# Rotary embedding folded into the weights: two TensorE folds replaced by one VectorE map on the queries' weights

## The diff under test

The scores use only products of a rotated query and a rotated key. With both rotations written as matrices, q'·k' = q·(Rq^T Rk)·k; here the product of the two is a symmetric 2x2 map on each pair of columns. So it is applied to the queries' weights alone, and the keys' weights stay as they are. Wq, Wk and Wv are laid out transposed and by chunk on the host. Wk is only split, from the loaded tile. Wq is turned by four VectorE instructions before ScalarE may split it. The second pair of Wv buffers goes, and wv events move to the first rounds of chunks 2 and 4. The constant loads move behind x; ScalarE's first instruction touches a one-column tile. ("wk", c) and ("wq", c) become one event each, at rounds 5 and 7 (before: two each, rounds 1, 3, 6 and 8).

```diff
 def rope_tables():
...
-    for c in range(NC):
-        for k, s in enumerate((1.0, 0.125)):
-            rot[c, k, o, o] = s * cos[c * 128 + o]
-            rot[c, k, o ^ 1, o] = s * sin[c * 128 + o]
...
+    own = np.stack([ca * ca + sb * sb, sa * sa + cb * cb], axis=1).reshape(-1)
+    other = np.repeat(sb * cb - sa * ca, 2)
+    return np.stack([own, other]) * 0.125
...
-    out = [("wk", 0, 0), ("wk", 0, 1)] + [("x", 0, i) for i in range(4)]
+    out = [("wk", 0, 0)] + [("x", 0, i) for i in range(4)]
...
-            out += [("wk", 1, 0), ("wk", 1, 1), ("wq", 1, 0), ("wq", 1, 1), ("wv", 1, 0), ("wv", 1, 1)]
+            out += [("wk", 1, 0), ("wq", 1, 0), ("wv", 1, 0), ("wv", 1, 1)]
...
-            if c < NC - 2 and i in (1, 3, 6, 8):
-                h = (1, 3, 6, 8).index(i)
-                side.append((("wk", "wq")[h // 2], c + 2, h % 2))
-            if c in (1, 3) and i in (2, 5):
-                side.append(("wv", (c + 3) // 2, i // 5))
+            if c in (2, 4) and i < 2:
+                side.insert(0, ("wv", c // 2 + 1, i))
+            if c < NC - 2 and i in (5, 7):
+                side.append((("wk", "wq")[i // 7], c + 2, 0))
...
-            for i in range(4):
-                kc = 4 * h + i
-                ins = e.matmul(po_[:, i * 128:(i + 1) * 128], raw[n % 2][:, kc * 128:(kc + 1) * 128],
-                               rot[c % 2][:, k * 128:(k + 1) * 128], start=True, stop=True)
-            ins.then_inc(s_pj, 1)
...
     @block.scalar
...
-        e.wait_ge(s_const, 96)
+        e.wait_ge(s_init, 1)
+        ident_act(warm[:], ones[:, 0:1])
...
+                if kind == "wv" and ev[1] >= 1 and ev[2] == 0:
+                    e.wait_ge(s_pj, PJ["V", ev[1] - 1, 19] + 1)
+                if kind == "wq":
+                    e.wait_ge(s_turn, 4 * ev[1] + 4)
+                else:
+                    e.wait_ge(s_raw[n % 2], 16 * (n // 2 + 1))
+                ident_act(hi, src).then_inc(s_whi, 1)
...
     @block.vector
...
+        def turn_wq(ev):
...
+            r4, t4 = [a.rearrange("p (k o two) -> p k o two", k=8, two=2) for a in (r, turn[:])]
+            r3 = r.rearrange("p (k o) -> p k o", k=8)
...
+            own = g[:, 0:128].unsqueeze(1).broadcast_to([128, 8, 128])
+            other = g[:, 128:256].rearrange("p (o two) -> p o two", two=2)
+            e.wait_ge(s_raw[n % 2], 16 * (n // 2 + 1))
+            e.wait_ge(s_rope[c % 2], 16 * (c // 2 + 1))
+            for i in range(2):
+                e.tensor_tensor(t4[:, :, :, i], r4[:, :, :, 1 - i],
+                                other[:, :, i].unsqueeze(1).broadcast_to([128, 8, 64]),
+                                op=ALU.mult).then_inc(s_turn, 1)
+            e.wait_ge(s_turn, 4 * c + 2)
+            e.tensor_tensor(r3, r3, own, op=ALU.mult).then_inc(s_turn, 1)
+            e.wait_ge(s_turn, 4 * c + 3)
+            e.tensor_tensor(r, r, turn[:], op=ALU.add).then_inc(s_turn, 1)
...
+            elif kind in ("wk", "wq", "wv"):
+                src, hi, lo = weight_places(ev)
+                if ev == ("wq", 0, 0):
+                    query_bias()
+                if kind == "wq":
+                    turn_wq(ev)
+                e.wait_ge(s_whi, RAW.index(ev) + 1)
+                sub(lo, src, hi).then_inc(s_wlo, 1)
...
     @block.sync
...
-        load_rot(0)
         load_raw(0)
-        for dst, src in ((ident, ident_c), (mask, mask_c), (killb, killb_in), (ceps, ceps_c),
-                         (cs, cs_c), (bcol, bqk)):
+        load_x(0)
+        for dst, src in ((cs, cs_c), (bcol, bqk), (ceps, ceps_c)):
+            e.dma_start(out=dst[:], in_=src).then_inc(s_small, 16)
+        load_raw(1)
+        load_rope(0)
+        load_x(1)
+        for dst, src in ((ident, ident_c), (mask, mask_c), (killb, killb_in)):
             e.dma_start(out=dst[:], in_=src).then_inc(s_const, 16)
-        load_x(0)
-        load_raw(1)
-        load_x(1)
-        load_rot(1)
+        load_rope(1)
         load_wf(0)
         load_wf(1)
```

More of the change, by code:

```diff
@@ L32, in rope_tables @@
     freqs = np.arange(H, dtype=np.float64)[:, None] * inv[None, :]
[L33 to L37, removed]
-    for c in range(NC):
-        for k, s in enumerate((1.0, 0.125)):
-            rot[c, k, o, o] = s * cos[c * 128 + o]
-            rot[c, k, o ^ 1, o] = s * sin[c * 128 + o]
-    cs = np.stack([cos.reshape(NC, 128).T, sin.reshape(NC, 128).T])
-    return rot.astype(np.float32), cs.astype(np.float32)
+    emb = np.concatenate([freqs, freqs], axis=-1).reshape(-1, 2)
+    ca, sa = np.cos(emb[:, 0]), np.sin(emb[:, 0])
+    cb, sb = np.cos(emb[:, 1]), np.sin(emb[:, 1])
+    own = np.stack([ca * ca + sb * sb, sa * sa + cb * cb], axis=1).reshape(-1)
+    other = np.repeat(sb * cb - sa * ca, 2)
+    return np.stack([own, other]) * 0.125
 def step_of(s):
@@ L87, in attention_order @@
         if i == 1:
-            out += [("wq", 0, 0), ("wq", 0, 1)]
+            out.append(("wq", 0, 0))
         if i >= 1:
@@ L135 @@
 ORDER = attention_order()
-CHUNKS = ("wk", "wq", "K", "Q", "V", "wt")
+CHUNKS = ("K", "Q", "V", "wt")
 PJ = {ev: n for n, ev in enumerate([e for e in ORDER if e[0] in CHUNKS])}
@@ L140 @@
 NEARLY = len([ev for ev in ORDER[:ORDER.index(("S", 0))] if ev[0] in CHUNKS])
-RAW = [ev for ev in ORDER if ev[0] == "wv" or (ev[0] in ("wk", "wq") and ev[2] == 1)]
+RAW = [ev for ev in ORDER if ev[0] in ("wk", "wq", "wv")]
 MASKS = {}
@@ L156, in build_nc @@
     xq = dram("xq", [NT * T, D])
-    wk, wq, wvt, wot, wf = [dram(n, [D, D]) for n in ("wk", "wq", "wvt", "wot", "wf")]
-    bqk = dram("bqk", [128, 5 * 8])
+    wk, wq, wot, wf = [dram(n, [D, D]) for n in ("wk", "wq", "wot", "wf")]
+    wvt = dram("wvt", [4 * 128, 8 * 256])
+    bqk = dram("bqk", [128, 4 * 8])
     bo, bf = dram("bo", [1, D]), dram("bf", [1, D])
@@ L163, in build_nc @@
     ctx_scr = [dram("ctx_scr_" + s, [128, 8 * NT * T], BF16, "Internal") for s in ("hi", "lo")]
[L165 to L170, removed]
+    rope = rope_tables()
+    rope_c = nc.inline_tensor(np.ascontiguousarray(
+        rope.reshape(2, NC, 128).transpose(1, 0, 2).reshape(1, NC * 256).astype(np.float32)),
+        "rope_c").ap()
+    cs_c = nc.inline_tensor(np.ascontiguousarray(np.concatenate(
+        [r.reshape(NC, 128).T for r in rope], axis=1).astype(np.float32)), "cs_c").ap()
     ident_c = nc.inline_tensor(np.eye(128, dtype=np.float32), "ident_c").ap()
@@ L204, in build_nc @@
     xl = enter(A, "xl", [128, 8 * TOK], BF16)
-    kqw, vw = [None, None], [None, None]
+    kqw = [None, None]
     def weights(i):
@@ L209, in weights @@
                   for n in ("k", "q")]
-        vw[i] = [enter(A, f"wv_{s}{i}", [128, 8 * 256], BF16) for s in ("hi", "lo")]
     weights(0)
+    vw = [enter(A, f"wv_{s}", [128, 8 * 256], BF16) for s in ("hi", "lo")]
+    turn = enter(A, "turn", [128, D])
+    wfst = [[enter(A, f"wfst_{s}{i}", [128, 512], BF16) for s in ("hi", "lo")] for i in range(2)]
     early = []
@@ L218, in build_nc @@
     ph = [enter(A, f"ph{i}", [128, 1024], BF16) for i in range(NPB)]
[L219 to L222, removed]
     pl = [enter(A, f"pl{i}", [128, 1024], BF16) for i in range(NPB)]
@@ L243, in build_nc @@
     cst = [[enter(A, f"cst_{s}{i}", [128, 256], BF16) for s in ("hi", "lo")] for i in range(2)]
-    rot = [enter(A, f"rot{i}", [128, 256]) for i in range(2)]
+    rope_sb = [enter(A, f"rope{i}", [128, 256]) for i in range(2)]
     mask = enter(A, "mask", [128, 256])
     ones = enter(A, "ones", [128, 64], BF16)
[L247 to L250, removed]
+    cs = enter(A, "cs", [128, 16])
+    bcol = enter(A, "bcol", [128, 32])
+    brot = enter(A, "brot", [128, 8])
+    btmp = enter(A, "btmp", [128, 8])
+    warm = enter(A, "warm", [128, 1])
     wfs = [enter(A, f"wfs{i}", [128, 48]) for i in range(2)]
@@ L305, in build_nc @@
     s_raw = [sem(f"raw_in{i}") for i in range(2)]
-    s_rot = [sem(f"rot_in{i}") for i in range(2)]
+    s_rope = [sem(f"rope_in{i}") for i in range(2)]
+    s_small = sem("small_consts_in")
     s_wfr = [sem(f"wfraw_in{i}") for i in range(2)]
@@ L325, in build_nc @@
     s_hi = sem("chunk_hi")
-    s_wvhi = sem("wv_hi_done")
+    s_whi = sem("weights_hi")
     s_phi = sem("probs_hi")
@@ L337, in build_nc @@
     s_lo = sem("chunk_lo")
-    s_wvlo = sem("wv_lo_done")
+    s_wlo = sem("weights_lo")
+    s_turn = sem("wq_turned")
     s_bias = sem("bias_step")
@@ L386, in bank_free, with weights_ready @@
             return bank_of(n)
[L388 to L396, removed]
-            for i in range(4):
-                kc = 4 * h + i
-                ins = e.matmul(po_[:, i * 128:(i + 1) * 128], raw[n % 2][:, kc * 128:(kc + 1) * 128],
-                               rot[c % 2][:, k * 128:(k + 1) * 128], start=True, stop=True)
-            ins.then_inc(s_pj, 1)
+        def weights_ready(ev):
+            n = RAW.index(ev) + 1
+            if n > w_seen[0]:
+                e.wait_ge(s_wlo, n)
+                w_seen[0] = n
+        w_seen = [0]
         x_seen = [0]
@@ L414, in project_kq @@
```

(124 more changed lines are left out.)

## What the kernel has to compute

```python
def _rope_headaxis(x):               # the angle depends on head and column
    ...
    x2 = jnp.stack([-x[..., 1::2], x[..., 0::2]], axis=-1).reshape(x.shape)
    return x * cos + x2 * sin
q = (x @ Wq.T + bq).reshape(b, s, h, d)
k = (x @ Wk.T + bk).reshape(b, s, h, d)
v = (x @ Wv.T + bv).reshape(b, s, h, d)
q = _rope_headaxis(q) / jnp.sqrt(jnp.float32(d))
k = _rope_headaxis(k)
...
scores = jnp.einsum('bcxhd,bcyhd->bhcxy', qc, k3)
...
probs = jax.nn.softmax(scores, axis=-1)
ctx = jnp.einsum('bhcxy,bcyhd->bcxhd', probs, v3).reshape(b, s, e)
return ctx @ Wo.T + bo
# then: layernorm(x + attention), a quantized 1024x1024 layer, layernorm again
```

## Baseline

| | before |
|---|---|
| time, median of 3 runs | 1482.66 us (1482.12 to 1485.39) |
| the profiled execution's own time | 1482.49 us |
| its span, slowest core | 1480.9 us (cores 1475.0 to 1480.9) |
| granted TensorE clock, cores | 0.962 to 0.964 |
| TensorE busy (page, part 1) | 1318.7 us, 89% |
| VectorE busy | 753.0 us, 51% |
| ScalarE busy | 708.3 us, 48% |
| GpSimd busy | 325.1 us, 22% |

### One profiled run, no edit

One profiled execution on the slowest core, in us unless ns is written; L12 is line 12 of the kernel. 1 busy time (PEld: TensorE's weight loads), 2 busy tenths in 40 slices (PEclk: granted clock), 3 DMA queues, 4 the chain that ended last, 5 costly groups with the idle time before them and its releaser, 6 DMA issues.

```text
span 1480.9 us, 30501 instructions; the slowest of 8 cores (1475.0 to 1480.9 us)
## 1 busy us (share of the span) xinstructions
PE 1318.7 (89%) x11904; PEld 831.6 (56%) x11904; DVE 753.0 (51%) x1044; ACT 708.3 (48%) x1046; POOL 325.1 (22%) x260
## 2 busy tenths in 40 slices
PE   3876799999999999999999999965668989999976
PEld 2554567767757767667766766654423444444432
DVE  2577744334433334443333434445466767686771
ACT  2322155455555555555555556677423443434342
POOL 0134321212211212212122112232322313131210
PEclk8999899999999999999999999999789999999988
DMA  8242220001000001010000000035420221201001
GB/s 259 96 125 58 65 76 26 9 30 41 23 30 23 9 30 40 23 30 8 26 27 9 12 9 12 13 115 181 129 75 29 72 86 57 81 34 43 29 15 43
DMA packets 74735, 77.72 MB, mean 52 GB/s; under 512 B 21600, under 2 KB 59744, under 8 KB 74336
## 3 DMA queue, kind: packets, MB, share of 16 engines
q1 hardware_dynamic: 74592, 75.76, 17.0%
HBM read 54.77 MB, written 20.97 MB: 51 GB/s over the span
## 4 chain that ended last, share of the span: by engine, by line
PE 57%; DVE 16%; issue 10%; ACT 9%; POOL 4%; SPq 1%; DMA 1%; DVEq 1%; ACTq 0%; POOLq 0%
PE pv L495 10%; PE pj L422 8%; PE pj L423 8%; PE pj L424 8%; PE sps L468 6%; PE pj L437 3%; PE pj L439 3%; PE pj L438 3%; DVE eq L877 3%; POOL pf L938 2%; PE pj L399 2%; ACT pf L658 1%; PE pff L566 1%; PE pff L567 1%; PE pff L568 1%
## 5 line engine op out<-in xcount | busy, mean ns | idle before, releaser
L742 DVE TENSOR_TENSOR pl<-pf,ph 128x1024 bf16<-128x1024 f32 x160 | 202.6, 1283 | 274.1 <-ACT ph L614 272.0
L938 POOL TENSOR_TENSOR pf<-pf,mask 128x256 f32<-128x256 f32 (+1 forms) x192 | 186.3, 992 | 680.2 <-ACT pf L658 680.2
L614 ACT ACTIVATE ph<-pf 128x1024 bf16<-128x1024 f32 x160 | 165.6, 1054 | 84.0 <-POOL pf L938 83.9
L658 ACT ACTIVATE pf<-sps,killb 128x1024 f32<-128x1024 f32 (+2 forms) x232 | 179.6, 846 | 2.3 <-PE sps L468 2.0
L437 PE MATMUL pj<-wv_hi,xh 128*128 128x256 bf16 x528 | 144.8, 274 | 0.0
L438 PE MATMUL pj<-wv_lo,xh 128*128 128x256 bf16 x528 | 144.5, 274 | 0.0
L439 PE MATMUL pj<-wv_hi,xl 128*128 128x256 bf16 x528 | 144.5, 274 | 0.0
L566 PE MATMUL pff<-wf_hi,xth 128*128 128x512 bf16 x256 | 100.7, 393 | 39.8 <-DVE xtl L890 36.0
L495 PE MATMUL pv<-ph,va 128*64 128x256 bf16 (+1 forms) x1152 | 105.7, 263 | 31.6 <-DVE pl L742 23.2
L422 PE MATMUL pj<-xh,wk_hi 128*128 128x512 bf16 x296 | 113.1, 382 | 2.0 <-DVE xl L742 2.0
L423 PE MATMUL pj<-xl,wk_hi 128*128 128x512 bf16 x296 | 112.6, 380 | 0.0
(11 more groups left out here) (153 smaller groups left out, 2519.2 us busy)
## 6 DMA issues: line engine op xcount, KB each, us to landing
xst<-xt SPq DMA_DIRECT2D x20, 512.0 KB, 8.9
xr<-xq SPq DMA_DIRECT2D x16, 512.0 KB, 4.6
out<-ot SPq DMA_DIRECT2D x16, 512.0 KB, 2.8
raw<-wk SPq DMA_DIRECT2D x8, 512.0 KB, 3.5
raw<-wvt SPq DMA_DIRECT2D x8, 512.0 KB, 4.8
wfraw<-wf SPq DMA_DIRECT2D x16, 256.0 KB, 3.4
raw<-wq SPq DMA_DIRECT2D x8, 512.0 KB, 3.7
ctx_scr_hi<-cst_hi SPq DMA_DIRECT2D x64, 64.0 KB, 1.5
```

The lines of the kernel that those rows point to most:

```text
L614: return e.activation(dst, src, AF.Identity, bias=bias, scale=1.0)
L658: ins = e.activation(dst[:, :, p0:p0 + n], src[:, :, p0:p0 + n], AF.Exp, bias=killb[:, key:key + 1], scale=1.0)
L742: sub = lambda o, a, b: e.tensor_tensor(o, a, b, op=ALU.subtract)
L938: ins = e.tensor_tensor(p, p, m, op=ALU.mult)
```

## Forecast, written ahead of the run

TensorE was taken to bound the rounds of chunks 0 to 5, with VectorE work nearly free. 1482.7 - 19 (steady chunks) - 6 (start) + 3 (prologue) gave about 1460 us, range 1448 to 1472.

## On the chip

The edit saved 0.67% of the run time.

| | before | after |
|---|---|---|
| time, median | 1482.66 us | 1475.22 us (fastest 1471.26) |
| ratio to before, 95% interval | | 0.9933 [0.9914, 0.9952] |
| span of the profiled execution, slowest core | 1480.9 us | 1471.2 us (own time 1473.09 us; cores 1463.2 to 1471.2) |
| TensorE busy | 1318.7 us | 1293.2 us |
| VectorE busy | 753.0 us | 780.6 us |

(Some executions had one die at a lower clock and a longer time; ratios leave them out.)

The account below looks back on a forecast made before the run.

Parts of the forecast that it names:

- Steady chunks: Rounds of chunks 0 to 5: removing the folds saves 25 us of TensorE, less 6 us lost, 19 us net.
- The share of the turn: Chunks 0 to 5: turning Wq on VectorE loses 1 us of TensorE time per chunk, 6 us in all.
- The price of the products: Chunks 0 to 5: the folds take 4.22 us of TensorE per chunk, 25 us over six chunks.
- The start: First key projection begins around 10 us instead of 16.67, without constants, fold and table load ahead: 6 us off.
- Wq of chunk 0: Prologue: a turn of 4 us in VectorE's queue, amid its quantizing chain, costs perhaps 3 us.
- The price of the four instructions: Turn of Wq on VectorE: two half-width instructions of about 0.69 us, two full-width of twice that, some 4.1 us per chunk.
- The prologue's end: Ahead of the first exponentials: folds go, but ScalarE sits through turn and Wv loads; called even.
- phase B: All that follows the attention: untouched by the change, no time gained or lost.
- The strongest opposite outcome: Turn delays exponentials 4 to 5 us per chunk, Wv reloads 5 us each: near 1490 us; chance of slower 0.05.

## Review

### Why the prediction was wrong: the prologue

The forecast was 1460 us, with 1448 to 1472 as the range; measured were 1475.22. The direction held, the size did not: 7.4 us faster, not 22. The main cause lies at the end of the prologue, the stretch in which chunk 0 is made ready. There ScalarE stood 5.28 us for VectorE's turn of Wq (the four instructions that apply the 2x2 map) and 7.84 us for the load of a half of Wv, before it could begin the first exponential, which came 15.7 us later than in the kernel before. With Wv's two events moved behind the first exponentials it came 8.3 us earlier, and the kernel took 1464.5 to 1465.4 us.

**Steady chunks, right.** The claim was that TensorE bounds these chunks, so that taking the two rotation products off it gives time (25 us), and that VectorE's turn of Wq would cost only 1 us per chunk, 19 us net. The chunk interval fell from 115.9 to 112.3 us, 21.6 us from the first exponential to the end of chunk 5. The share of the turn was put too high: with the turn cut to one column pair in these chunks the interval stayed at 112.3 us and the ratio to before was 0.9937 against 0.9933. The price of the products was a little too high as well. Their busy time, 4.22 us per chunk, adds up four bursts of eight records, and the end of each burst is counted while the next matmul runs already. In the trace of before eight records took 1.06 us of busy time, but the next burst began 0.89 us after the first:

```profile
188.05 1.06 PE L399 MATMUL pj<-rot,raw 128*128 128x128 f32 x8
188.94 2.84 PE L399 MATMUL sps<-rot,raw 128*128 128x128 f32 x24
```

At 0.111 us a record, an estimate from these two rows, 32 of them hold TensorE 3.56 us, close to the 3.6 us that the interval lost.

**The start, wrong.** Forecast were 6 us off, because the first key projection would no longer wait for constants, a product and a table load. It did start 5.7 us earlier (11.01 us). But the next thing TensorE needs is the second half of chunk 0's Wv, whose load stood behind two blocks of x, constants and more: it was split from 29.65 us on, where before had 31.09, and the value projections were read 0.5 us earlier, not 6. With that one load put ahead of the second block of x the kernel took 1464.02 us.

**Wq of chunk 0, too small by more than half.** A turn of 4 us in VectorE's queue was to cost 3 us in the prologue. TensorE's wait for Wq went from 3.6 to 13.5 us, and the first query projection came 7.4 us later than before, 7.9 on top of the value projections' -0.5. The price of the four instructions was right, 4.0 us from 59.20 to 63.16 us. Left out was that they came in series with everything else: VectorE only reached them when it had split the key projection (56.8 us) and had spent 2.3 us on the queries' bias, and behind the turn came a split of 1,024 columns on ScalarE and on VectorE, 2.4 us, where the products had been split in halves of 512 while TensorE went on. With Wq turned in VectorE's idle time ahead of the value projections, the kernel took 1463.95 us. Of the loss, 3.0 us are made good by the first scores, which are only 4.4 us late: ahead of them four bursts of chunk 1's products (3.90 us busy) are gone.

**The prologue's end, the main cause.** The forecast was that the products go here, that ScalarE must sit through the turn and the Wv loads ahead of the first exponentials, and that the two are even. They were not: the first scores were 4.4 us late, the first exponential 15.7. ScalarE takes its program in order, and it stood 5.28 us for the turn of chunk 1's Wq and 7.84 us for a half of Wv that is needed only two rounds later. One wait led to the other: the load could be issued only once the turned Wq had been split from the same float32 tile, and then took 7.7 us to land (issued at about 205.5 us). In the kernel before this tile was free as soon as TensorE had read it. The page "PSUM — Partial Sum Buffer" of the Trainium skill, section "Engine vs sequencer instructions", says that the queues of ScalarE, VectorE and GpSimd are strictly first in, first out; the trace agrees: the exponential, whose scores were there by 200.6 us, began at 214.21, only behind the last weight split. With the two Wv events moved behind the first exponentials the ratio was 0.9879, not 0.9933, and the exponential came at 205.92 us.

The 11.3 us that were lost between first scores and first exponential are ScalarE's waits and order, not TensorE's clock: in that stretch after, ScalarE reads only loaded tiles and what VectorE made of them. On the eight cores the stretch took 3.8 to 6.9 us before and 12.9 to 16.4 after, so the slowest core's loss is at the upper end. TensorE's granted clock was 0.95 from 190 to 325 us, against 1.00 before (1.00 is the higher of its two levels, 2.4 GHz); with the Wv events moved it was still 0.96, so this stall is not shown to be its cause. What the clock cost can be read from two cores of the kernel after: in the 20 us behind the first exponential one had a clock of 0.74 and the other 1.00, and from there to the end of chunk 0 they took 121.3 and 119.2 us. An estimate from these is 2 us.

**The sum.** Forecast: -19 (steady), -6 (start), +3 (Wq of chunk 0), 0 (prologue's end), 0 (phase B, all that follows the attention). Measured by events: -21.6, -0.5, +7.9, and +8.3 from there to the first exponential (a gain of 3.0, then a loss of 11.3); the last chunks +-0, phase B -3.7. So the step that failed is the prologue: it was put at -3 us and measured +15.7. Of these 18.7 us its end makes 8.3, the start 5.5 and chunk 0's Wq 4.9. The three moves told above in one kernel gave 1454.76 and 1456.93 us, 26 to 28 us below before, so this time was there to be had.

The strongest opposite outcome named was that the turn holds the exponentials in every chunk by 4 to 5 us and that the single Wv buffer costs 5 us at each of three reloads. Its terms add up to 47 to 55 us with 8 turns, not to the 35 to 50 given. Of it, the turn's hold cost time only ahead of the first exponential, and one reload was dear, in another way: what it had to wait for was the float32 tile that it lands in, not the Wv buffer. In chunks 1 to 4 the interval is 112.3 us, with a reload (2 and 4) and without.

**Left open.** From the last context store to the end, in phase B (output projection, layernorm and the quantized layer), which the change does not touch, the eight cores took 411.5 to 412.6 us after, and 414.5 to 416.1 before. The profile shows the same waits there; on the slowest core before, two stretches had a clock of 0.91 and 0.96 where after had 1.00. Why was not looked for. So 3.7 of the 9.7 us by which the span fell have no cause shown.

### What to carry to other kernels

Here the work taken off a full engine came back in full in the steady part. Before adding that up, walk once through the part where the full engine is not full. There each engine's program order decides, and one weight event ahead of the first real work can hold all of it. Ask of each moved step what stands behind it in the same queue, and which buffer it keeps from its next load. Price a burst by the distance of starts, not by busy time, in which neighbouring bursts overlap.

### What the runs showed of the hardware

Two instructions on eight columns took 0.85 and 1.22 us on VectorE in the kernel after, where their like took 0.16 to 0.17 us before. VectorE's and GpSimd's timelines there:

```profile
56.70 0.85 DVE L750 TENSOR_TENSOR brot<-bcol,cs 128x8 f32<-128x8 f32 x1
57.48 0.15 DVE L751 TENSOR_TENSOR btmp<-bcol,cs 128x8 f32<-128x8 f32 x1
57.73 1.22 DVE L753 TENSOR_TENSOR brot<-brot,btmp 128x8 f32<-128x8 f32 x1
```

```profile
56.27 1.26 POOL L949 TENSOR_TENSOR wft<-wft,wfe 128x512 f32<-128x512 f32 x1 [4.28 <-DVE wfe L819]
57.67 1.26 POOL L951 TENSOR_TENSOR wft<-wft,wfe 128x512 f32<-128x512 f32 x1
```

Each ends within 0.03 us of the GpSimd instruction beside it (57.55 and 57.53; 58.95 and 58.93). The one at 57.48, between the two, took 0.15 us. When Wq's event was moved to where GpSimd is idle, all three took 0.16 to 0.17 us. A longer instruction shows the same, VectorE's first and GpSimd's below it:

```profile
48.63 2.24 DVE L742 TENSOR_TENSOR xl<-xst,xh 128x1024 bf16<-128x1024 f32 x1
```

```profile
48.52 1.26 POOL L949 TENSOR_TENSOR wft<-wft,wfe 128x512 f32<-128x512 f32 x1 [47.83 <-DVE wfe L819]
```

The same split takes 1.23 us beside an idle GpSimd. In all three cases the VectorE instruction, which has two inputs in SBUF, was lengthened by what was left of GpSimd's at its start, less some 0.15 us: by 1.01 us where 1.15 were left here, by 0.69 of 0.83 and by 1.05 of 1.20 in the short ones. The page "GPSIMD Engine Reference" of the Trainium skill, section "1. Specifications", says that GpSimd shares its SBUF interfaces with VectorE and contends with VectorE instructions that have two SBUF inputs; the trace agrees, and shows the size here: nearly the whole rest of the neighbour's instruction, however short one's own.
